# Batch 1's scores and u of key blocks 2 and 3 in one product each, and f16 low halves in batch 0's up products, with ScalarE writing the f16 weights

### What does this kernel compute?

```python
x = x + attn(layernorm(x), w_attn, w_o)
#   q, k, v = split(x @ w_attn.T, 3); q = q / W
#   in blocks of W tokens, keys are the block before and the block itself
#   sim = where(keep, q @ k.T, 0); attn = square(relu(sim)); out = attn @ v @ w_o.T
x = x + ffn(layernorm(x), w1, w2, w3)
#   quantize(w) = clip(round(w / (mean(abs(w)) + 1e-8)), -1, 1)
#   hidden = sigmoid(x @ quantize(w1).T) * (x @ quantize(w2).T); out = hidden @ quantize(w3).T
```

### Which lines change?

Batch 1's second half of u and of scores becomes two calls of scores_and_u, one for key block 2 at u's place, one for key block 3 at the scores' place; the semaphore counts on u23_lo_ready and u3_hi_ready move by one batch. Batch 0's x2 low part is f16 and its up products use w12T_16. drain_ternary writes every FFN up tile twice, to w12T and to w12T_16, and GpSimd's copy_w12 goes. ScalarE drains fills 0 to 2 ahead of u_high(1), and the others around x2_high(0).

```diff
--- before.py
+++ after.py
@@ -169,7 +169,7 @@
         u3_hi_ready, u23_lo_ready = sem("u3_hi_ready"), sem("u23_lo_ready")
         x_hi_ready, x_lo_ready = sem("x_hi_ready"), sem("x_lo_ready")
         x2_hi_ready, x2_lo_ready = sem("x2_hi_ready"), sem("x2_lo_ready")
-        w12_copied, w3_copied = sem("w12_copied"), sem("w3_copied")
+        w3_copied = sem("w3_copied")
         waits_alone = sem("waits_alone")
 
         block = ctx.enter_context(nc.Block())
@@ -201,7 +201,6 @@
             return [(above3[:, k, c * P:(c + 1) * P], below3[:, k, c * P:(c + 1) * P])
                     for c, k in (divmod(i, KD) for i in range(lo, hi))]
 
-        COPIES12 = [(lo, min(lo + 4, nb12)) for lo in range(0, nb12, 4)]
 
         def bank_of(b, stage, h):
 
@@ -410,7 +409,7 @@
                 x_hi, x_lo = xT_of(b)
                 bk = a_take(b, UV if j == 2 else SC, 1, need=ZT)
                 if j == 3:
-                    pe.wait_ge(u23_lo_ready, (b - 2) * 2 + 1)
+                    pe.wait_ge(u23_lo_ready, (b - 1) * 2 + 1)
                 js = slice(j * P, (j + 1) * P)
                 three(bk[:, (j - 2) * P:512], [(x_hi[:, k, js], x_lo[:, k, js], zw_hi[:, k, j * P:], zw_lo[:, k, j * P:])
                                                for k in range(KD)]).then_inc(a_full, 1)
@@ -423,9 +422,9 @@
 
                     bk = a_take(b, YA, h, need=UV)
                     pe.wait_ge(at_lo_ready, b * 2 + h + 1)
-                    if h == 1 and not (isinstance(b, int) and b < 2):
-
-                        pe.wait_ge(u23_lo_ready, (b - 1) * 2)
+                    if h == 1 and not (isinstance(b, int) and b == 0):
+
+                        pe.wait_ge(u23_lo_ready, b * 2)
                     for i in (2 * h, 2 * h + 1):
                         terms = []
                         for j in ([i - 1] if i else []) + [i]:
@@ -445,8 +444,6 @@
                         pe.wait_ge(a_drained, turn_of(b, X2T, B - 1) + 2)
                     else:
                         pe.wait_ge(x2_lo_ready, b * KD)
-                    if not (isinstance(b, int) and b == 0):
-                        pe.wait_ge(w12_copied, len(COPIES12))
                 again = not (isinstance(b, int) and b == 0 and n < 2)
                 if again:
                     if n == 1:
@@ -454,8 +451,7 @@
                     else:
                         pe.wait_ge(gate_ready, b * NU + n - 1)
                 chunks = [n, HC + n] if n < HC else [2 * HC]
-                first = isinstance(b, int) and b == 0
-                for w, part, lows in ((w12T, x2T_hi, 0), (w12T, x2T_lo, 1) if first else (w12T_16, x2T_lo16, 1)):
+                for w, part, lows in ((w12T, x2T_hi, 0), (w12T_16, x2T_lo16, 1)):
                     for g, c in enumerate(chunks):
                         if again and lows == 0 and g == 1 and n != 1:
 
@@ -555,12 +551,14 @@
             attend(0)
             pe.wait_ge(ternary_ready, 4)
             turn_ternary((2,))
-            u_products(1)
+            u_first(1)
+            scores_and_u(1, 2)
             pe.wait_ge(tails_ready, 2)
             turn_ternary(range(3, len(FILLS12)))
             pe.wait_ge(total_ready, 3)
             turn(0, X2T, xn2, xn2_ready)
-            scores(1)
+            scores_first(1)
+            scores_and_u(1, 3)
             up(0, 0)
             up(0, 1)
             attend(1, (0,))
@@ -703,8 +701,11 @@
                     lo, hi = fill_range(n)
                     dst = w12T[:, :, :, :].rearrange("p k c q -> p (k c q)") if n < len(FILLS12) else \
                         w3T[:, :, :].rearrange("p c d -> p (c d)")
-                    act.activation(dst[:, lo * P:hi * P], FILL_BANKS[n][:, 0:(hi - lo) * P], ACT.Copy)\
-                       .then_inc(prep_drained, 1)
+                    last = act.activation(dst[:, lo * P:hi * P], FILL_BANKS[n][:, 0:(hi - lo) * P], ACT.Copy)
+                    if n < len(FILLS12):
+                        dst = w12T_16[:, :, :, :].rearrange("p k c q -> p (k c q)")
+                        last = act.activation(dst[:, lo * P:hi * P], FILL_BANKS[n][:, 0:(hi - lo) * P], ACT.Copy)
+                    last.then_inc(prep_drained, 1)
 
             def abs_sums(col, c, n, rows):
 
@@ -748,14 +749,13 @@
             z_high(1, (0,))
             squares(0, 1)
             z_high(1, (1,))
-            drain_ternary((0,))
+            drain_ternary((0, 1, 2))
             u_high(1, (0,))
-            drain_ternary((1, 2))
-            u_high(1, (1,))
-            drain_ternary((3, 4))
-            x2_high(0, (0,))
-            drain_ternary((5,))
-            x2_high(0, (1,))
+            u_high_behind_scores(1, 2)
+            drain_ternary((3,))
+            x2_high(0)
+            drain_ternary((4, 5))
+            u_high_behind_scores(1, 3)
             squares(1, 0)
             gates(0, 0)
             gates(0, 1)
@@ -929,7 +929,7 @@
                 if j == 2:
                     dve.wait_ge(a_hi, highs_of(b, UV, B - 1) + 2)
                 else:
-                    dve.wait_ge(u3_hi_ready, b - 1)
+                    dve.wait_ge(u3_hi_ready, b)
                 dve.tensor_tensor(u_lo[:, j, :], a_bank[1][:, 2 * P:], u_hi[:, j, :].bitcast(F32), ALU.subtract)\
                    .then_inc(u23_lo_ready, 1)
 
@@ -944,7 +944,7 @@
 
             def x2_low(b):
                 for k in range(KD):
-                    low(b, X2T, k, x2T_hi[:, k, :], (x2T_lo if isinstance(b, int) and b == 0 else x2T_lo16)[:, k, :])
+                    low(b, X2T, k, x2T_hi[:, k, :], x2T_lo16[:, k, :])
 
             def mask(b, h):
                 dve.wait_ge(a_full, turn_of(b, SC, B - 1) + h + 1)
@@ -1070,11 +1070,14 @@
             thresholds(2)
             norm2(0, 0, False)
             norm2(0, 1, False)
-            u_low(1)
+            u_low(1, (0,))
+            u_low_behind_scores(1, 2)
+            mask_block(1, 2)
             first_stats(2)
             x2_low(0)
             mask(1, 0)
-            mask(1, 1)
+            u_low_behind_scores(1, 3)
+            mask_block(1, 3)
             moments(2, stats1, stats1_done, mv1, mv1_ready)
             dve.wait_ge(thr_ready, 5)
             compare(above3[:, :, 0:H], w3_n[:, :, :], thr, 2, ALU.is_gt)
@@ -1234,14 +1237,6 @@
 
                 pool.tensor_copy(w3T_16[:, c0:c1, :], w3T[:, c0:c1, :].bitcast(F32)).then_inc(w3_copied, 1)
 
-            def copy_w12(ns):
-
-                pool.wait_ge(prep_drained, len(FILLS12))
-                flat, flat16 = (w[:, :, :, :].rearrange("p k c q -> p (k c q)") for w in (w12T, w12T_16))
-                for n in ns:
-                    lo, hi = COPIES12[n]
-                    pool.tensor_copy(flat16[:, lo * P:hi * P], flat[:, lo * P:hi * P].bitcast(F32)).then_inc(w12_copied, 1)
-
             pool.memset(ident[:, :], 0.0).then_inc(zeroed, 1)
             pool.memset(neg_half[:, :], -0.5).then_inc(zeroed, 1)
             pool.memset(ones[:, :], 1.0).then_inc(zeroed, 1)
@@ -1294,7 +1289,6 @@
             pool.wait_ge(prep_drained, N_FILLS)
             copy_w3(4, HC)
             inv_std2(1, (1,))
-            copy_w12(range(len(COPIES12)))
             hid_low(0, 2)
             hid_low(0, 3)
```

### What does the profiler show before the change?

How to read it: one execution, slowest core, us unless ns; L and a number is a source line. 1 busy time by engine, 2 the same in 40 slices (tenths; PEclk the granted TensorE clock), 3 DMA queues, 4 the chain that set the end, 5 groups by cost and what they waited for, 6 DMA issues and landing times.

```text
span 229.2 us, 4477 instructions
## 1 busy us (share of the span) xinstructions
PE 224.7 (98%) x1434; PEld 182.7 (80%) x1434; DVE 185.3 (81%) x395; ACT 126.3 (55%) x232; POOL 122.3 (53%) x145
## 2 busy tenths in 40 slices
PE   7999999999999999999999999999999999999995
PEld 7898898888977798758977798768977798768574
DVE  2799999789899979699879989799879936684353
ACT  1479466643755745555455745564465744464461
POOL 1720777689628741574436942574437822565350
PEclk9999999999999999999999999999999999999999
DMA  6993432000315040603023040603033040200202
GB/s 192 336 309 112 162 110 77 0 6 5 86 31 155 1 92 3 183 0 70 22 60 123 0 92 0 183 0 83 8 74 109 0 94 0 93 4 0 92 0 92
DMA packets 17661, 17.54 MB, mean 77 GB/s; under 512 B 1136, under 2 KB 17392, under 8 KB 17648
## 3 DMA queue, kind: packets, MB, share of 16 engines
q1 hardware_dynamic: 17104, 16.85, 26.1%
q10 hardware_dynamic: 544, 0.52, 0.7%
HBM read 7.41 MB, written 4.19 MB: 51 GB/s over the span
## 4 chain that ended last, share of the span: by engine, by line
PE 95%; DMA 2%; DVE 1%; SPq 0%; issue 0%
PE a_bank L348 36%; PE up L464 35%; PE d_bank L489 17%; DMA wat<-in_L_attn_w_attn_dram 2%; PE up L348 1%; PE d_bank L512 1%; PE up L512 1%; PE a_bank L339 1%; PE a_bank L489 1%; PE up L504 1%; PE up L505 1%; PE d_bank L339 0%; PE d_bank L580 0%; PE up L339 0%; DVE below L1013 0%; PE d_bank L504 0%
## 5 line engine op out<-in xcount | busy, mean ns | idle before, releaser
L1217 POOL TENSOR_TENSOR hid_lo<-hid,hid_hi 128x512 f16<-128x512 f32 x39 | 50.6, 1307 | 24.6 <-ACT hid_hi L692 24.5
L464 PE MATMUL up<-x2T_hi,w12T 128*128 128x512 f32 x176 | 53.9, 424 | 0.0
L992 DVE TENSOR_TENSOR hid<-up,gate 128x512 f32<-128x512 f32 (+1 forms) x48 | 32.9, 684 | 18.5 <-ACT gate L682 16.8
L464 PE MATMUL up<-x2T_lo,w12T 128*128 128x512 f16 (+1 forms) x176 | 46.6, 383 | 0.0
L682 ACT ACTIVATE gate<-up 128x512 f32<-128x512 f32 x40 | 23.9, 598 | 38.6 <-PE up L464 38.5
L865 DVE TENSOR_SCALAR xn<-xs,mv,rstd 128x256 f32<-128x256 f32 (+1 forms) x64 | 38.7, 687 | 1.8 <-POOL rstd L1202 1.5
L1224 POOL TENSOR_TENSOR at_lo<-sc_sq,at_hi 128x512 fp32r<-128x512 f32 (+1 forms) x16 | 18.3, 1159 | 39.9 <-ACT at_hi L674 39.9
L464 PEld LDWEIGHTS up<-x2T_hi,w12T 128*128 128x128 f32 x176 | 31.9, 189 | 7.8
L464 PEld LDWEIGHTS up<-x2T_lo,w12T 128*128 128x128 f16 (+1 forms) x176 | 15.8, 109 | 20.5 <-issue 11.2
L692 ACT ACTIVATE hid_hi<-hid 128x512 fp32r<-128x512 f32 x40 | 25.1, 627 | 6.7 <-DVE hid L992 6.4
L348 PE MATMUL a_bank<-zw_hi,xT_hi 128*128 128x256 f32 (+2 forms) x88 | 27.9, 317 | 0.0
(11 more groups left out here) (142 smaller groups left out, 451.5 us busy)
## 6 DMA issues: line engine op xcount, KB each, us to landing
xs<-in_L_attn_x_dram SPq DMA_DIRECT2D x7, 512.0 KB, 3.6
out_dram<-xs SPq DMA_DIRECT2D x7, 512.0 KB, 3.3
w_n<-turned SPq DMA_DIRECT2D x24, 128.0 KB, 2.7
wat<-turned SPq DMA_DIRECT2D x20, 128.0 KB, 2.7
w_n<-in_L_ffn_w_dram SPq DMA_DIRECT2D x2, 640.0 KB, 6.8
w_n<-in_L_ffn_w_dram SPq DMA_DIRECT2D x1, 704.0 KB, 8.4
wat<-in_L_attn_w_attn_dram SPq DMA_DIRECT2D x1, 512.0 KB, 4.7
xs<-in_L_attn_x_dram SPq DMA_DIRECT2D x1, 256.0 KB, 3.4
```

Of the source, the lines that this page charges most:

```text
L464: last = pe.matmul(up_bank[n % 2][g][:, :], w[:, k, c, :], part[:, k, :], start=(lows == 0 and k == 0), stop=(lows == 1 and k == KD - 1))
L992: dve.tensor_tensor(hid[rows, n % 2, :], up_bank[n % 2][1 if n < HC else 0][rows, :], gate[rows, n % 2, :], ALU.mult).then_inc(hid_ready, 1)
L1217: pool.tensor_tensor(o, i, h.bitcast(F32), ALU.subtract).then_inc(hid_lo_ready, 1)
```

### What were the times without the change?

| what | value |
|---|---|
| median of 3 runs | 231.92 us (231.1 to 232.25) |
| profiled execution, its own time | 231.19 us |
| its span | 229.2 us |
| PE busy | 224.7 us (98%) |
| PEld busy | 182.7 us (80%) |
| DVE busy | 185.3 us (81%) |
| ACT busy | 126.3 us (55%) |
| POOL busy | 122.3 us (53%) |
| chain that ended last, share of PE | 95% |
| granted TensorE clock, mean | 0.999 |

### What was predicted before the run?

TensorE was taken as the bound, busy for 98% of the span. The terms -0.40 - 0.5 + 0.25 gave -0.65 us, from 231.92 to 231.3 us, range 230.5 to 232.0.

### What happened to the run time?

Run time stayed within half a per cent, down by 0.29%.

The changed kernel takes 230.48 us (median of 17 runs, 230.03 to 230.92) against 231.24 us of the kernel before (17 runs); the ratio is 0.9971, 95% interval 0.9960 to 0.9981, or 0.67 us less (0.44 to 0.92, as 231.24 x (1 - ratio)). The profiled execution took 230.32 us, its span is 228.6 us, at a granted clock of 1.0. Before, 231.19 and 229.2 us.

A forecast was written before the change was run, and what follows sets the result against it.

The forecast's parts named there:

- Fused products take 0.40 us off TensorE: Batch 1's u and scores of key blocks 2 and 3: fewer, wider matmuls on TensorE, 0.40 us less.
- The new wait in front of up(0, 0) costs 0.25 us: At up(0, 0), TensorE is ready before VectorE's low half of x2, so some 0.25 us of the gain is lost.
- f16 low halves bring 0.5 us over six chunks: Batch 0's up products: shorter f16 groups, partly repaid by the f32 group behind; 0.5 us less over six chunks.
- Moving the casts costs and brings nothing: FFN up weights: ScalarE's six extra tile copies fall in waits or end near 36 us; GpSimd's lost casts were off the path.
- The strongest other way, a late ScalarE, at 232.5 us: Second drains delay x2_high or the scores' squares; at_hi, sigmoid table load and chunk 0's gate slip about 1 us: about 232.5 us.

### Why the difference agreed with the forecast and two of its terms did not

The changed kernel measures 0.67 us less than before (ratio 0.9971, 0.9960 to 0.9981), and 0.65 us less was forecast. The forecast time of 231.3 us started from a median of 231.92 us for the kernel before, which has 231.24 us in 17 runs. Taken off 231.92, the measured difference gives 231.25 us, well inside the forecast range; the measured 230.48 us itself lies just below the range's lower end of 230.5, as the kernel before was timed lower too. The difference agrees; the parts of the sum did not all come out.

The gain has two causes of about equal size. The first is shown: the f16 low halves of batch 0's up products. With them and the moved casts alone, without the fused products, the time from a product that no change touches (near 25 us) to batch 2's z (near 52 us) fell from 27.19 to 26.86 us; the full change has 26.85. The fused products alone left it at 27.20. The second lies outside the span, the time from the first to the last instruction: an execution of the changed kernel takes 1.75 us more than its span, on average, and one of the kernel before 2.07 us. It goes with the fused products: alone they gave 1.74 us there (1.70 to 1.77 in 12 executions), while the low halves and casts without them, timed beside them, gave 2.06 (1.74 to 2.97). Why they do that is open. The means add up: span 229.03 to 228.72 us, outside 2.07 to 1.75 us, together 0.62 us less.

- *Fused products take 0.40 us off TensorE.* Right as TensorE time: u's second half went from 1.42 to 1.40 us, the scores' second half from 1.42 to 1.05. What is saved are the 128 columns of block 3 that its scores no longer compute, 6 x 128 of them. Inside the span all of it was lost at once, to the next term. The 0.44 us (0.09 to 0.76) that the fused products alone took off the time are mostly the 0.3 us outside the span, which the forecast did not have.
- *The new wait in front of up(0, 0) costs 0.25 us.* The mechanism and the place were right, the size too small. TensorE was ready at 35.86 us, VectorE's low half of x2 ended at 36.04, and up(0, 0) started at 36.19; the first f32 group then took 0.99 instead of 0.93 us. The 0.18 us up to the supplier's end were forecast, as 0.25. (The forecast had TensorE ready at 36.0 us; its own 0.40 us off 36.52 give 36.12, and a wait of 0.11 to 0.21 us up to that end.) The 0.15 us from there to TensorE's start and the 0.06 us of the slower first group were not in the sum. With x2's low half and the first score mask put ahead of the next batch's statistics on VectorE, the same stretch fell by 0.41 us, to 26.44, and the time to 229.88 us (ratio 0.9949, 0.9932 to 0.9966). The same reordering on the kernel with separate products left the stretch at 27.18 us. So this term should have been 0.4 us: the wait cancels the fused products.
- *f16 low halves bring 0.5 us over six chunks.* This term was mis-sized: it measured 0.33 us. Next to f32 groups it was read rightly, 0.24 us off the group and 0.19 back on the one behind. The failing step was to take the full 0.24 us where the turns of the ternary weights (bf16) or of batch 2 follow. There the f16 group itself takes 0.87 us up to the next start, so these places give the same 0.06 us as the others.
- *Moving the casts costs and brings nothing.* The runs bear this out: with the move alone the stretch is 27.18 us, and the ratio 0.9998 (0.9982 to 1.0014). ScalarE's extra copies fit into its idle time: from 28 to 37 us it went from 4.49 to 6.48 us busy, and x2's high half was done at 34.25 us, while VectorE came to it at 34.77.
- *The strongest other way, a late ScalarE, at 232.5 us.* It did not come: the sigmoid of the first chunk ran at 39.13 us, against 39.33 before.

Inside the span the traces thus make the sum -0.39 - 0.33 + 0.39 = -0.33 us, where -0.40 - 0.5 + 0.25 was forecast. The timed 0.67 us (0.44 to 0.92) reaches the forecast's 0.65 only with the 0.3 us outside the span, for which the forecast had no term. That the total agrees is luck: two terms were too favourable by about 0.3 us together, and an unforeseen gain of the same size made up for them.

The first two profiles suggested another source for that 0.3 us. The one of the kernel before began the touched stretch at 25.11 us and that of the changed kernel at 24.85. But the unchanged kernel profiled again had 24.81, and seven of eight profiles lie between 24.49 and 24.85, whatever the kernel, so this is scatter between executions. With 12 runs against 23, the unchanged kernel timed against itself gave a ratio of 0.9985 (0.9964 to 1.0005): a few tenths of a microsecond are at the limit of what the timed ratio can show.

### What carries over to other kernels?

When a product is shortened on the engine that is busy all the time, look up who supplies the next product and when it ended. A supplier that was ready 0.3 us ahead becomes the wait, and what its engine does just before it (here 1.3 us of statistics for a later batch) is what to reorder. Do that together with the shortening; here each of the two alone left the stretch from 25 to 52 us as it was, and both together took 0.4 us off it. For effects of a few tenths of a microsecond, measure between two instructions that enclose the change: that distance was 27.19 us in both profiles of the same kernel, where the spans differed by 0.3 us. Then compare the time outside the span as well, over all executions; half of this change's gain is there.

### What did the runs show of the hardware?

Putting f16 groups of 512 columns between f32 ones (in fp32r form) gained little here. Four f16 matmuls take 0.69 us from start to start instead of 0.93, but about 0.19 us come back on an f32 group behind them. Before 128-column turns the four take 0.87 us, both before the bf16 turns of the ternary weights and before the f32 turns of batch 2 (46.53 to 47.40 us in the changed kernel). The net is 0.06 us a chunk. These are the starts that the profile gives; the traces do not tell how much of the shift is in the record and how much in the engine.

The weight loads themselves did get faster. PEld, by operation, 36 to 51 us of the changed kernel (mean ns is the second number behind the bar).

```profile
L460 PEld LDWEIGHTS up<-x2T_hi,w12T 128*128 128x128 f32 x22 | 3.8, 189 | 1.2 <-ACT w12T L707 0.4
L460 PEld LDWEIGHTS up<-x2T_lo,w12T 128*128 128x128 f16 x22 | 1.7, 98 | 2.8 <-issue 1.6
```

The Trainium skill, TensorE: Matmul & The Clock Gate, section Weight-path perf modes — Fast Weight Load (FWL) and DoubleRow, says that loads of 128 weights run in a fast mode if the type isn't FP32, measured at about twice the speed; 189 against 98 ns agrees. The faster loads and the f16 operands together moved the chunk by no more than those 0.06 us; which of the two did it was not separated.

The start of an execution differs: the same kernel reached the product near 25 us at 25.11 us in one profile and at 24.81 in the next. The time outside the span scatters as well, from 1.69 to 3.37 us over the 102 executions without the fused products, but from 1.70 to 1.81 us over the 37 with them.
